# Keeping the scratch of the routing weights in a PSUM bank instead of SBUF

### What does this kernel compute?

```python
def ffn(x, Wg, We_gate, We_up, We_down, Ws_gate, Ws_up, Ws_down, Wsg):
    xt = x.reshape(-1, 128)
    gates = softmax(xt @ Wg.T)                      # 16 experts
    scores, inds = top_k(gates, 2)
    scores = scores / scores.sum(-1, keepdims=True)
    h = silu(einsum('td,ehd->teh', xt, We_gate)) * einsum('td,ehd->teh', xt, We_up)
    y_all = einsum('teh,edh->ted', h, We_down)      # 64 hidden values an expert
    y = (take_along_axis(y_all, inds[:, :, None], 1) * scores[:, :, None]).sum(1)
    shared = (silu(xt @ Ws_gate.T) * (xt @ Ws_up.T)) @ Ws_down.T     # 256 hidden values
    return y + sigmoid(xt @ Wsg.T) * shared

x = x + 0.5 * ffn(layernorm(x), ...)
x = x + attention(layernorm(x), ...)                # 16 heads of 8, causal
x = x + 0.5 * ffn(layernorm(x), ...)
```

### What was edited?

The indices as numbers (`ixf`), the two weights and their helper (`rw`), the first expert's weighted mask (`e1w`, before written over `e1`), their sum (`cf`) and its rest (`cr`) are views of the front's PSUM bank. The masks `e1` and `e2`, the tanh values `th` and the parts `cp` stay in SBUF.

```diff
-        ixf = sb("ixf", [P, TC, 2])
-        rw = sb("rw", [P, 3, TC])
-        cf = sb("cf", [P, TC, NR])
-        cr = sb("cr", [P, TC, NR])
...
+                def scratch(self, bank, at, shape):
+                    n = math.prod(shape)
+                    names = "abc"[:len(shape)]
+                    flat = ps[:, bank, at:at + n]
+                    return flat.rearrange(f"p ({' '.join(names)}) -> p {' '.join(names)}", **dict(zip(names[1:], shape[1:])))
+
-                def experts(self, c):
+                def experts(self, c, bank=FRONT_BANK):
+                    ixf = self.scratch(bank, 0, (TC, 2))
...
-                    step(dve.tensor_copy(ixf[:], ix8[:, :, 0:2]))
+                    step(dve.tensor_copy(ixf, ix8[:, :, 0:2]))
...
-                def weigh(self, c):
+                def weigh(self, c, bank=FRONT_BANK):
                     s = self.s
+                    rw = self.scratch(bank, 0, (3, TC))
+                    e1w = self.scratch(bank, 16, (TC, E))
+                    cf = self.scratch(bank, 128, (TC, NR))
+                    cr = self.scratch(bank, 256, (TC, NR))
                     dve.wait_ge(s["th_ready"], c + 1)
...
-                    dve.tensor_tensor(e1[:], e1[:], rw[:, 2, :].unsqueeze(2).broadcast_to([P, TC, E]), ALU.mult)
+                    dve.tensor_tensor(e1w, e1[:], rw[:, 2, :].unsqueeze(2).broadcast_to([P, TC, E]), ALU.mult)
                     step(dve.tensor_tensor(e2[:], e2[:], rw[:, 0, :].unsqueeze(2).broadcast_to([P, TC, E]), ALU.mult))
-                    step(dve.tensor_tensor(cf[:, :, 0:E], e1[:], e2[:], ALU.add))
+                    step(dve.tensor_tensor(cf[:, :, 0:E], e1w, e2[:], ALU.add))
                     ge(dve, s["cT_psum"], c)
-                    step(dve.tensor_copy(cp[:, :, 0, :], cf[:]))
-                    step(dve.tensor_tensor(cr[:], cf[:], cp[:, :, 0, :], ALU.subtract))
-                    step(dve.tensor_copy(cp[:, :, 1, :], cr[:]))
-                    dve.tensor_tensor(cp[:, :, 2, :], cr[:], cp[:, :, 1, :], ALU.subtract).then_inc(s["cp_ready"], 1)
+                    step(dve.tensor_copy(cp[:, :, 0, :], cf))
+                    step(dve.tensor_tensor(cr, cf, cp[:, :, 0, :], ALU.subtract))
+                    step(dve.tensor_copy(cp[:, :, 1, :], cr))
+                    dve.tensor_tensor(cp[:, :, 2, :], cr, cp[:, :, 1, :], ALU.subtract).then_inc(s["cp_ready"], 1)
...
-            second.experts(0)
-            second.weigh(0)
+            second.experts(0, FRONT_BANK2)
+            second.weigh(0, FRONT_BANK2)
```

More of the change, by code:

```diff
@@ L22 @@
 from concourse import mybir
+import math
 from contextlib import ExitStack
```

### What does the profiler show before the change?

One profiled execution on the slowest core, in us unless ns is written; L12 is line 12 of the kernel. 1 busy time (PEld: TensorE's weight loads), 2 busy tenths in 40 slices (PEclk: granted clock), 3 DMA queues, 4 the chain that ended last, 5 costly groups with the idle time before them and its releaser, 6 DMA issues.

```text
span 466.4 us, 8550 instructions
## 1 busy us (share of the span) xinstructions
PE 437.0 (94%) x3084; PEld 235.5 (51%) x3084; DVE 364.4 (78%) x770; ACT 314.5 (67%) x628; POOL 175.0 (38%) x189
## 2 busy tenths in 40 slices
PE   1889999999999899999999999999998999999995
PEld 0556666676563323232323232323436777767673
DVE  2958777778869789999999999998537686877753
ACT  5364667665564688888888888887786555464543
POOL 5165555544562503030303031313213454454553
PEclk9999999999999899999999999999999999999999
DMA  8730000311651330202020200000000000000000
GB/s 242 164 71 12 0 3 0 119 63 42 198 213 51 111 112 3 93 2 92 2 93 2 92 2 3 3 2 2 0 2 1 1 1 0 2 24 22 1 22 23
DMA packets 21598, 22.07 MB, mean 47 GB/s; under 512 B 2962, under 2 KB 17170, under 8 KB 21556
## 3 DMA queue, kind: packets, MB, share of 16 engines
q1 hardware_dynamic: 21556, 21.53, 15.1%
HBM read 11.74 MB, written 9.44 MB: 45 GB/s over the span
## 4 chain that ended last, share of the span: by engine, by line
PE 73%; DVE 9%; ACT 7%; issue 5%; POOL 4%; DMA 1%; POOLq 0%; DVEq 0%; ACTq 0%
PE ps L1027 15%; PE ps L1013 10%; PE ps L795 7%; PE ps L980 7%; PE ps L797 6%; PE ps L796 6%; ACT pr L771 4%; PE ps L862 3%; PE ps L856 3%; PE ps L843 3%; PE ps L857 3%; POOL hl L496 2%; PE ps L990 2%; PE ps L919 1%; DVE pr L1238 1%
## 5 line engine op out<-in xcount | busy, mean ns | idle before, releaser
L771 ACT ACTIVATE pr<-ps 128x512 f32<-128x512 f32 (+2 forms) x320 | 153.7, 569 | 29.5 <-PE ps L1013 28.0
L496 POOL TENSOR_TENSOR hl<-pr,hh 128x512 fp32r<-128x512 f32 x79 | 102.1, 1294 | 94.7 <-ACT hh L596 94.7
L1325 DVE TENSOR_REDUCE m<-ps 128x2 f32<-128x1024 f32 (+1 forms) x96 | 108.3, 1172 | 1.6 <-PE ps L990 0.4
L1228 DVE TENSOR_TENSOR pr<-ps,pr 128x512 f32<-128x512 f32 x80 | 55.1, 688 | 53.5 <-ACT pr L566 42.0
L535 POOL TENSOR_SCALAR_AFFINE_SELECT pr<-pr 128x512 f32<-128x512 f32 x64 | 41.5, 661 | 142.8 <-ACT pr L771 142.8
L566 ACT ACTIVATE pr<-ps 128x512 f32<-128x512 f32 x80 | 47.7, 596 | 64.5 <-PE ps L797 63.6
L1013 PE MATMUL ps<-Qs,Ks 50*128 50x512 bf16 (+3 forms) x384 | 83.6, 330 | 3.4 <-ACT pr L771 2.9
L1027 PE MATMUL ps<-pr,Vs 128*9 128x512 f32 (+3 forms) x768 | 80.9, 494 | 1.2 <-POOL pr L535 1.2
L980 PE MATMUL ps<-Ks,Qs 48*128 48x512 bf16 (+3 forms) x384 | 71.9, 329 | 1.4 <-DVE mmx L1325 0.7
L1013 PEld LDWEIGHTS ps<-Qs,Ks 50*128 50x128 bf16 x384 | 25.1, 93 | 79.9 <-ACT pr L771 70.3
L1238 DVE TENSOR_TENSOR pr<-ps,pr 128x512 f32<-128x512 f32 x80 | 54.2, 680 | 1.7 <-POOL hl L496 1.5
(11 more groups left out here) (136 smaller groups left out, 618.4 us busy)
## 6 DMA issues: line engine op xcount, KB each, us to landing
rows<-oT SPq DMA_DIRECT2D x48, 128.0 KB
Qs<-rows SPq DMA_DIRECT2D x16, 256.0 KB, 3.6
Ks<-rows SPq DMA_DIRECT2D x16, 256.0 KB, 4.1
rows<-pads SPq DMA_DIRECT2D x2, 1024.0 KB, 11.3
x<-in_x SPq DMA_DIRECT2D x1, 768.0 KB, 10.4
out_dram<-x SPq DMA_DIRECT2D x3, 256.0 KB, 2.3
oT<-in_w_gate SPq DMA_DIRECT2D x1, 640.0 KB, 5.3
oT<-in_w_up SPq DMA_DIRECT2D x1, 640.0 KB, 6.5
```

What stands on the lines that cost most here:

```text
L496: pool.tensor_tensor(hl[:, g % 2, :], hidden(ffn_sems.index(s), g), hh[:, g % 2, :].bitcast(F32), ALU.subtract)\
L771: act.activation(pr[:, U % NPB, h:h + n, 0:w], ps[:, st_bank(i), 0:n * w].rearrange("k (h q) -> k h q", h=n), ACT.Exp)\
L1228: dve.tensor_tensor(su[:, g % 3, :], ps[:, U_BANKS[f % 2], :], sg[:, f % 2, :], ALU.mult).then_inc(s["su_done"], 1)
L1325: dve.reduce_max(old[:, pair:HQ:PAIRS], ps[:, banks[0]:banks[1] + 1, 0:w], AX.X).then_inc(a_done, 1)
```

### How fast was the old version?

| | |
|---|---|
| time, median of 3 runs | 467.84 us (467.48 to 467.91) |
| the profiled execution | 468.07 us, span 466.4 us |
| busy: TensorE, VectorE, ScalarE, GpSimd | 437.0 (94%), 364.4 (78%), 314.5 (67%), 175.0 us (38%) |
| the chain that ended last | TensorE 73%, VectorE 9%, ScalarE 7% |
| TensorE's waits for `cp`, before L820 | 2.4 us in 3 times, longest 1.1 us |
| VectorE copy of 128x68 values out of PSUM (L1189) | mean 220 ns, 8 times |
| VectorE cast of 128x68 values within SBUF (L1218) | mean 197 ns, 8 times |
| subtraction L1219, min, median, max | 228, 230, 1204 ns |
| products L1214 and L1215, min, median, max | 224, 225, 641 and 216, 218, 665 ns |
| share of the granted TensorE clock | 0.994 |

### What did the forecast say?

The prediction took TensorE, busy for 94% of the span, to bound the kernel. Its terms of -1.1, -0.4 and +0.2 us summed to -1.3 us, or 466.5 us, range 465.8 to 467.7.

### What happened to the run time?

Run time stayed within half a per cent, down by 0.34%.

| | before | after |
|---|---|---|
| time, median of 13 runs each | 467.74 us (467.14 to 470.15) | 466.39 us (465.43 to 467.17) |
| ratio | | 0.9966, 95% interval 0.9953 to 0.998 |
| span of the profiled execution | 466.4 us | 464.2 us |
| TensorE's waits for `cp` | 2.4 us, 3 times | 0.4 us, once |

The change makes the kernel 1.35 us faster by the medians, and the ratio corresponds to 0.9 to 2.2 us. The two profiled executions lie 2.2 us apart. That is one pair; the medians decide the size, and the traces say where time went. Two of the 13 runs before, and ten of all 51 runs of that kernel told of here, lie near 470 us; none of the 13 runs after does.

A forecast was written before the change was run, and what follows sets the result against it.

The forecast's parts named there:

- The first wait: Chunk 1 of the first block: the stretched subtraction shortens and TensorE's 1.09 us wait for the split weights disappears, -1.1 us.
- At the second block: Start of the second block: two products lose their stretches; TensorE gains 0.4 of 0.83 us, limited by ScalarE's oT copy.
- The wait in the opening: Third wait, 0.5 us, no stretch: nine dependent operations may each be some 0.02 us longer out of PSUM, +0.2 us.
- The way to the other side: Each dependent operation costs 0.15 us more, about 1.4 us a chain; waits keep or grow, about 469 us; slower 0.08.
- the other five chunks: Chunks without a TensorE wait for the split weights: VectorE's chain was said to end early enough there.

### Why was the prediction right, and where one step missed?

The prediction was 466.5 us, faster by 1.3; the measured time is 466.39 us against 467.74, faster by 1.35 us (ratio 0.9966, 0.9953 to 0.998). The main cause is the one it named: VectorE's small operations inside SBUF were held while a GpSimd operation ran, TensorE waited for the weights at the end of their chain, and an operand in PSUM frees them. It is shown from both sides. With all scratch left in SBUF and only one GpSimd subtraction made to wait until the weights of chunk 1 were done, VectorE's subtraction fell from 1.19 to 0.23 us and the kernel took 466.89 us against 467.69. With that and just the two weights in PSUM it took 466.26 against 467.94, a ratio of 0.9965, the whole gain of the change. No run shows that an operand in PSUM is worth time by itself.

Point by point:

- *The first wait, 1.09 us in chunk 1 of the first block, disappears.* It did: the transposes of the weights start at 44.62 us in the trace instead of 45.70.
- *At the second block, TensorE gains 0.4 of its 0.83 us, because its next product needs ScalarE's copy of oT.* The mechanism was right and is visible after: the wait for the weights is gone, and TensorE's product now waits 0.42 us for that copy. The size was a little less: the product comes 1.81 us earlier than before and the work just ahead of it 1.50, so 0.3 us are gained there.
- *The wait in the opening grows by 0.2 us, since nine dependent operations are each some 0.02 us longer out of PSUM.* Mis-sized. Only the two casts are longer, 197 and 199 against 229 and 230 ns; the two-input operations that were not stretched differ by 10 ns at most. The start of the transposes there moved from 19.79 to 19.80 us: no loss. The way to the other side, 0.15 us more for each operation, is out by the same durations. (By its own figures that way led to about 470 us and not 469: 1.4 us more in each chain, less the stretches, are some 2.3 us over the three waits.)
- *In the other five chunks the chain ends early enough.* This step missed. In the last chunk of the second block the subtraction was stretched too, 1.20 us at 433.44, and the weights were still in time. But VectorE works in order, so its next product came late, ScalarE waited 1.42 us for that, copied the transposed weights late, and TensorE stood 0.38 us for the copy. After the change that wait is not there. With only the one GpSimd subtraction of chunk 1 moved, which changes nothing here, it stays at 0.39 us. With the weights alone in PSUM a cast was held here for 1.17 us, ScalarE waited 1.16 us, and TensorE not at all, so only the last part of the delay cost time. The list of TensorE's waits for the weights could not show this; ScalarE's waits did.

By the starts of TensorE's products the two traces thus show 1.1, 0.3 and 0.4 us, 1.8 in all, where the prediction had 1.1, 0.4 and a loss of 0.2. That its sum came so near to the 1.35 us of the medians is in part luck. The profiled executions lie 2.2 us apart, and two more places add to that.

Near 412 us TensorE waits for GpSimd's low part, 0.44 us before and 0.23 after. With the weights in PSUM and the sum and the rest in SBUF this wait is 0.21 us, and with the weights in SBUF 0.44 to 0.48, so it goes with the weights; the path to it was not followed.

Between 160 and 166 us the trace of after gains another 0.6 us. In that stretch of every trace, behind a wait of TensorE for ScalarE of 0.73 us, the granted clock is for a while at its lower level, 1.2 GHz (its mean is 0.72 from 160 to 166 us before and from 158 to 164 after), and a wait of 0.29 us for the attention's mask is there before and not after. Kernels with no edit near that stretch gain or lose up to 0.6 us in it, so I don't count it to the change. Small losses spread over the rest take back some 0.4 us. How much of all this is the difference between executions stays open, as the interval of 0.9 to 2.2 us is wide.

The hold has a second form that the prediction did not mention: operations with a single input, from SBUF to SBUF, are held as well. Before, the scaling at the head of the chain took 0.35 to 0.43 us in six of its eight calls, against 0.16. With the weights alone in PSUM, the subtraction started 0.04 us ahead of GpSimd and was short, and the next cast was held for 1.16 us instead; the wait fell only from 1.09 to 0.84 us and the kernel took 467.22 us against 467.69. So the change works because it takes the whole tail of the chain, casts included, out of reach, and not because of one subtraction.

The Trainium skill has this rule on its page "SBUF — State Buffer", section "Who interferes with whom": VectorE and GpSimd share one pair of SBUF ports; a VectorE instruction with two SBUF inputs (against a GpSimd instruction that reads SBUF), or a copy, cast or scaling in a mode that uses both ports, and a GpSimd instruction exclude each other for a whole instruction, and issue order decides who waits. This case's traces agree for VectorE: its held operations end 0.03 to 0.09 us after GpSimd's, and the one that started 0.04 us ahead was not held. That GpSimd is held in its turn hardly shows: its subtractions that started 0.04 us behind VectorE's took 1.33 to 1.35 us, and those that started first 1.31 and 1.33.

### What carries over to other kernels?

When one VectorE operation takes several times the median of its line, look at what GpSimd runs in that stretch and whether both end together; if so, move an operand of every small SBUF-only operation in that stretch to PSUM, or the GpSimd operation out of it, since curing one operation hands the hold to the next. Then follow a late operation beyond its own consumer: on an engine that works in order, it also delays the unrelated operations behind it. And cap the gain by what the waiting engine needs next.

### What did the runs show of the hardware that was not expected?

Scratch in PSUM costs VectorE almost nothing for operations this small. Two-input operations of 128x64 and 128x68 took 212 to 236 ns with a PSUM operand against 217 to 230 ns unstretched within SBUF, and scalings of 128x4 took 160 against 162 ns. The Trainium skill, page "Perfetto Trace Analysis", section "Optimizing Scalar/DVE Operations", gives VectorE an access overhead of about 60 ns in SBUF and about 125 ns in PSUM, as busy time. No such difference shows here: not in these durations, nor in the spacing of two products in a row, 0.14 us with the weights in either place. Casts of 128x68 are the exception, 229 ns out of PSUM against 197 within SBUF.

At the start of the second block TensorE's clock fell once, behind idle time. In the profiled execution of the kernel with only sum and rest in PSUM (469.62 us), TensorE had stood idle 0.90 and 0.91 us when its granted clock fell at about 352 us. By stretches of the span (bounds, us, TensorE busy and matmuls, granted clock as a share of full speed, share of DMA, GB/s):

```profile
345.00:352.00 7.00, 5.21 (x55) 1.00 0.00 1
352.00:356.00 4.00, 3.98 (x16) 0.57 0.01 4
356.00:360.00 4.00, 4.00 (x22) 1.00 0.00 0
```

Until about 356 us the products went at the lower level, 1.2 GHz, with 0.63 us instead of 0.40 each, and the stretch from the first product of the block to that of its second slice took 3.72 us (352.46 to 356.18) where the kernel before took 2.29 (352.31 to 354.60). The traces of the other kernels show the full 2.4 GHz there, though the kernel before had stood idle 0.90 and 0.83 us at the same place; what decides between the two was not shown. Nor was it shown whether such a drop is behind the longest times of the kernel before, up to 470.65 us, since no such execution was profiled.
